# Attention with one copy of the keys, scores over half-height matmuls and causal zeros written behind the exponential

## What was changed

The keys are kept in one copy of 128 rows, two heads of 64. Every score matmul, in both passes, takes only the head's own 64 rows. The order of the rounds and of the tiles of maxima is by head now, with the heads of the maxima exchanged for odd pairs. In the causal stages the matmul that adds the mask is gone; POOL sets the causal zeros in the probabilities behind the exponential, and the value product waits for that. POOL's chain for the rows of maxima has four operations in place of six, and it writes the rows in place. The clearing of the keys at the start is gone.

```diff
...
-    k.kT = sb("kT", [P, KEY_BUFS, 2, N], BF16)
+    k.kT = sb("kT", [P, KEY_BUFS, N], BF16)
...
-                dve.memset(k.kT[:, :, :, :], 0.0)
...
         if causal:
             at = {0: 0, 1: 512, 3: 896, 2: 1024}
-            rounds = [[(j, 0, 0)] for j in range(2)] + [[(j, 1, 0), (j, 3, 384)] for j in range(2)]
-            rounds += [[(j, 2, 0)] for j in range(2)]
+            rounds = [r for j in range(2) for r in ([(j, 0, 0)], [(j, 1, 0), (j, 3, 384)], [(j, 2, 0)])]
             key_order = (0, 1, 3, 2)
+            max_order = [(t, j) for j in (1, 0) for t in range(NT)]
         else:
             at = {kt: 512 * kt for kt in range(NT)}
-            rounds = [[(j, kt, 0)] for kt in range(NT) for j in range(2)]
+            rounds = [[(j, kt, 0)] for half in range(2) for j in range(2) for kt in (2 * half, 2 * half + 1)]
             key_order = tuple(range(NT))
+            max_order = [(t, j) for half in range(2) for j in (1, 0) for t in (2 * half, 2 * half + 1)]
         R = len(rounds)
         PAIRS = H // 2
 
         def q_from(kt):
             return P * kt if causal else 0
+
+        def head_rows(j):
+            return slice(SLOT * j, SLOT * j + SLOT)
+
+        def max_tile(p, i):
+
+            t, j = max_order[i]
+            return t, j if p % 2 == 0 else 1 - j
...
             timed.append((max(first - 10.3, -2 + 4.5 * p), ("turn_max", p)))
-            timed += [(max(first - 9.3, -1 + 4.5 * p) + 0.8 * i, ("turn_max_out", p, i)) for i in range(3)]
-            timed += [(first + 2 * t + j, ("max", p, t, j)) for t in range(NT) for j in range(2)]
+            timed += [(max(first - 9.3, -1 + 4.5 * p) + 0.8 * i, ("turn_max_out", p, i)) for i in range(2)]
+            timed += [(first + i, ("max", p, i)) for i in range(2 * NT)]
             timed += [(first + 7.1, ("max_rows", p)), (first + 10.9, ("turn_q", p)), (first + 11.9, ("turn_q_out", p))]
             timed += [(first + START + r * 8 / R, ("score", p, r)) for r in range(R)]
+            timed += [(first + START + (r + 1) * 8 / R, ("select", p, r)) for r in range(R)]
...
-            timed += [(e + (1.5 if final else 2.3), ("av", g, kt)) for e, kt in zip(ends, key_order)]
+            behind = 2.0 if final and causal else 1.5 if final else 3.0 if causal else 2.3
+            timed += [(e + behind, ("av", g, kt)) for e, kt in zip(ends, key_order)]
...
                     wait_apart(max_read, max_read(b, 8 * (p + 1)))
-                    pool.tensor_copy(nm_hi[:, hs, :], rowmax[:, hs, :]).then_inc(max_part.sem, 1)
+                    pool.tensor_copy(rows(0), rowmax[:, hs, :]).then_inc(max_part.sem, 1)
                     pool.wait_ge(max_part.sem, max_part(b, 3 * p + 1))
-                    pool.tensor_tensor(nm_rest[:, hs, :], rowmax[:, hs, :], nm_hi[:, hs, :],
-                                       ALU.subtract).then_inc(max_part.sem, 1)
-                    pool.tensor_copy(rows(0), nm_hi[:, hs, :])
+                    pool.tensor_tensor(nm_rest[:, hs, :], rowmax[:, hs, :], rows(0), ALU.subtract).then_inc(max_part.sem, 1)
                     wait_apart(max_part, max_part(b, 3 * p + 2))
-                    pool.tensor_copy(nm_mid[:, hs, :], nm_rest[:, hs, :]).then_inc(max_part.sem, 1)
+                    pool.tensor_copy(rows(1), nm_rest[:, hs, :]).then_inc(max_part.sem, 1)
                     pool.wait_ge(max_part.sem, max_part(b, 3 * p + 3))
-                    pool.tensor_tensor(rows(2), nm_rest[:, hs, :], nm_mid[:, hs, :], ALU.subtract)
-                    pool.tensor_copy(rows(1), nm_mid[:, hs, :]).then_inc(max_rows.sem, 1)
+                    pool.tensor_tensor(rows(2), nm_rest[:, hs, :], rows(1), ALU.subtract).then_inc(max_rows.sem, 1)
+
+                def select_step(b, p, r):
+
+                    n, g = R * p + r, p // 2
+                    kts = [c[1] for c in rounds[r]]
+                    own = probs[:, g % 2, 2 * (p % 2) + rounds[r][0][0], :]
+                    blocks = own.rearrange("p (b c) -> p b c", c=P)
+                    first, last = at[kts[0]] // P, at[kts[-1]] // P
+                    own = blocks[:, first:last + 1:max(last - first, 1), :]
+                    pool.wait_ge(probs_sb.sem, probs_sb(b, n + 1))
+                    pool.affine_select(out=own, in_=own, compare_op=ALU.is_ge, fill=0.0, base=0,
+                                       pattern=[[0, len(kts)], [1, P]], channel_multiplier=-1).then_inc(causal_sb.sem, 1)
...
-                    own = slice(SLOT * (i - 1), SLOT * i)
-                    ins = act.copy(kT[own, p % KEY_BUFS, i - 1, :], TK[own, :])
-                    if i == 2:
-                        ins.then_inc(k_sb.sem, 1)
+                    act.copy(kT[:, p % KEY_BUFS, :], TK[:, :]).then_inc(k_sb.sem, 1)
...
-                def max_step(b, p, t, j):
-                    n = 8 * p + 2 * t + j
+                def max_step(b, p, i):
+                    n, (t, j) = 8 * p + i, max_tile(p, i)
...
+                    n, (t, j) = 8 * p + i, max_tile(p, i)
+                    if n == 0:
...
-                    n = 8 * p + 2 * t + j
                     if n >= 3:
                         pe.wait_ge(max_read.sem, max_read(b, n - 2))
-                    ins = pe.matmul(S1[n % 3][:, 0:keys(t)], qT_max[:, p % QUERY_BUFS, P * t:P * t + P],
-                                    kT[:, p % KEY_BUFS, j, 0:keys(t)], start=True, stop=True)
+                    ins = pe.matmul(S1[n % 3][:, 0:keys(t)], qT_max[head_rows(j), p % QUERY_BUFS, P * t:P * t + P],
+                                    kT[head_rows(j), p % KEY_BUFS, 0:keys(t)], start=True, stop=True)
                     ins.then_inc(max_ps.sem, 1)
...
                     for j, kt, col in rounds[r]:
                         w = N - q_from(kt)
                         out = S2[n % 3]
-                        ins = pe.matmul(out[:, col:col + w], kT[:, p % KEY_BUFS, j, P * kt:P * kt + P],
-                                        qT[:, buf, p % 2, q_from(kt):N], start=True, stop=not causal)
-                        if causal:
-                            ins = pe.matmul(out[:, col:col + P], k.identb[:, :], k.mask_kq[:, :],
-                                            start=False, stop=True)
+                        ins = pe.matmul(out[:, col:col + w], kT[head_rows(j), p % KEY_BUFS, P * kt:P * kt + P],
+                                        qT[head_rows(j), buf, p % 2, q_from(kt):N], start=True, stop=True)
                     ins.then_inc(score_ps.sem, 1)
 
                 def av_step(b, g, kt):
                     done = max(r for r in range(R) if kt in [c[1] for c in rounds[r]])
-                    pe.wait_ge(probs_sb.sem, probs_sb(b, R * (2 * g + 1) + done + 1))
+                    ready = causal_sb if causal else probs_sb
+                    pe.wait_ge(ready.sem, ready(b, R * (2 * g + 1) + done + 1))
...
```

More of the change, by code:

```diff
@@ L149, in open_buffers @@
     k.identb = sb("identb", [P, P], BF16)
-    k.mask_kq = sb("mask_kq", [P, P], BF16)
     k.mask_wide = sb("mask_wide", [P, N])
@@ L270, in make_masks @@
     pool.memset(k.mask_wide[:, :], 0.0).then_inc(k.masks_made, 1)
-    pool.memset(k.mask_kq[:, :], 0.0).then_inc(k.masks_made, 1)
-    pool.wait_ge(k.masks_made, 2)
+    pool.wait_ge(k.masks_made, 1)
     pool.affine_select(out=k.mask_wide[:, N - P:N], in_=k.mask_wide[:, N - P:N], compare_op=ALU.is_ge, fill=NEG,
                        base=0, pattern=[[-1, P]], channel_multiplier=1).then_inc(k.masks_ok, 1)
-    pool.affine_select(out=k.mask_kq[:, :], in_=k.mask_kq[:, :], compare_op=ALU.is_ge, fill=NEG,
-                       base=0, pattern=[[1, P]], channel_multiplier=-1).then_inc(k.masks_ok, 1)
     pool.memset(k.q_parts[:, :, :, 51:SLOT], 0.0).then_inc(k.masks_ok, 1)
-MASKS_OK = 4
+MASKS_OK = 3
 class MlaFold:
@@ L383, in attention @@
         nm_rest = sb("nm_rest", [P, H, NT])
-        nm_hi = sb("nm_hi", [P, H, NT], BF16)
-        nm_mid = sb("nm_mid", [P, H, NT], BF16)
         probs = sb("probs", [P, 2, 4, NT * N])
@@ L443, in attention @@
         score_ps = signal("score_ps", PAIRS * R)
+        causal_sb = signal("probs_causal", PAIRS * R)
         probs_sb = signal("probs_sb", PAIRS * R)
@@ L545, in _ @@
                     fold.pool(pool)
-                run(pool, {"max_rows": max_rows_step})
+                run(pool, {"max_rows": max_rows_step, **({"select": select_step} if causal else {})})
                 if causal:
@@ L788, in turn_max_step, with max_step @@
                         keep_clock(pe, k, bank[6], 8)
-                def max_step(b, p, t, j):
-                    if p == 0 and t == 0 and j == 0:
+                def max_step(b, p, i):
+                    n, (t, j) = 8 * p + i, max_tile(p, i)
+                    if n == 0:
                         pe.wait_ge(rest_sb.sem, rest_sb(b, NT))
                         pe.wait_ge(v_sb.sem, v_sb(b, NT))
-                    if t == 0 and j == 0:
+                    if i == 0:
                         pe.wait_ge(k_sb.sem, k_sb(b, p + 1))
```

(5 more changed lines are left out.)

## What the kernel has to compute

```python
def attention(x):                       # full, L0_attn
    q, k, v = split(x @ w_qkv)          # 16 heads, HD = 8
    attn = softmax(einsum('bhnd,bhmd->bhnm', q * scale, k))
    return einsum('bhnm,bhmd->bhnd', attn, v) @ w_proj + b_proj
...
def _mla(h, Wq, Wdkv, Wuk, Wuv, Wo):    # causal, L0_ffn, used twice
    q, c = h @ Wq, h @ Wdkv
    k, v = c @ Wuk, c @ Wuv
    scores = einsum('bqhd,bkhd->bhqk', q, k) / sqrt(hd)
    scores = where(tril(ones((S, S), bool)), scores, -1e9)
    return einsum('bhqk,bkhd->bqhd', softmax(scores), v) @ Wo
```

## Where the time went without the edit

| what | value |
|---|---|
| time before, median of 3 runs | 491.5 us (475.41 to 503.17) |
| profiled execution, own time | 477.12 us |
| its span on the slowest core | 475.3 us |
| PE busy | 427.2 us, 90% of the span |
| PEld busy | 267.1 us, 56% |
| DVE busy | 287.4 us, 60% |
| ACT busy | 229.5 us, 48% |
| POOL busy | 122.8 us, 26% |
| chain that ended last, by engine | PE 64%, DVE 16%, issue 7%, ACT 6%, POOL 4% |

### Profiler output for the unedited kernel

How to read it: one execution, slowest core, us unless ns; L and a number is a source line. 1 busy time by engine, 2 the same in 40 slices (tenths; PEclk the granted TensorE clock), 3 DMA queues, 4 the chain that set the end, 5 groups by cost and what they waited for, 6 DMA issues and landing times.

```text
span 475.3 us, 9087 instructions; the slowest of 8 cores (465.7 to 475.3 us)
## 1 busy us (share of the span) xinstructions
PE 427.2 (90%) x3153; PEld 267.1 (56%) x3153; DVE 287.4 (60%) x1090; ACT 229.5 (48%) x505; POOL 122.8 (26%) x309
## 2 busy tenths in 40 slices
PE   8978888999799999789889999999699999987796
PEld 4545444776334325455446767787577878662275
DVE  5866734239978826767634269434748484838832
ACT  2677653335588874678634340333262626250031
POOL 4121141711111121111330013400735252637000
PEclk9999999999999999999999995899898999998899
DMA  5820000000000000000007550000000000000000
GB/s 126 248 73 3 2 1 0 2 0 2 0 2 1 1 2 0 1 2 1 2 3 203 89 155 1 0 3 1 1 2 0 1 2 0 2 0 1 0 1 24
DMA packets 13949, 11.40 MB, mean 24 GB/s; under 512 B 1288, under 2 KB 12880, under 8 KB 13904
## 3 DMA queue, kind: packets, MB, share of 16 engines
q1 hardware_dynamic: 13216, 10.50, 8.7%
q10 hardware_dynamic: 688, 0.33, 0.3%
HBM read 10.56 MB, written 0.26 MB: 23 GB/s over the span
## 4 chain that ended last, share of the span: by engine, by line
PE 64%; DVE 16%; issue 7%; ACT 6%; POOL 4%; DMA 1%; DVEq 0%; POOLq 0%; ACTq 0%
PE bank L133 8%; PE bank L1159 6%; PE bank L835 6%; PE bank L1144 4%; PE bank L774 3%; DVE masked L707 3%; PE bank L820 3%; PE bank L2428 3%; PE bank L2393 3%; DVE att_rowmax L710 3%; PE bank L800 3%; PE bank L2356 2%; PE bank L764 2%; PE bank L1630 2%; PE bank L1534 1%
## 5 line engine op out<-in xcount | busy, mean ns | idle before, releaser
L133 PE MATMUL bank<-blank 128*128 128x512 bf16 x239 | 68.8, 410 | 4.6 <-DVE mosa_work L1412 3.8
L707 DVE CUSTOM_DVE_ANT_0 masked<-bank,mask_wide 128x128 bf16<-128x128 f32 (+3 forms) x128 | 57.3, 487 | 24.2 <-PE bank L800 23.3
L610 ACT ACTIVATE mla_probs<-bank 128x512 f32<-128x512 f32 (+1 forms) x96 | 48.0, 530 | 24.6 <-PE bank L823 23.3
L710 DVE TENSOR_REDUCE att_rowmax<-bank 128x1 f32<-128x512 f32 x64 | 40.6, 683 | 8.1 <-PE bank L800 8.1
L610 ACT ACTIVATE att_probs<-bank 128x512 f32<-128x512 f32 x64 | 35.0, 614 | 11.2 <-PE bank L820 11.0
L133 PEld LDWEIGHTS bank<-blank 128*128 128x128 bf16 x239 | 23.4, 108 | 26.6 <-DVE mosa_work L1412 7.5
L800 PE MATMUL bank<-attn_kT,mla_qT_max 128*128 128x128 bf16 (+3 forms) x128 | 34.4, 301 | 2.3 <-DVE mla_rowmax L707 1.4
L1159 PEld LDWEIGHTS bank<-expert_w,moe_hidden 128*128 128x128 f32 x256 | 30.6, 192 | 7.8 <-issue 5.7
L820 PE MATMUL bank<-mla_qT,attn_kT 128*128 128x512 bf16 (+3 forms) x128 | 33.5, 300 | 0.0
L1030 ACT ACTIVATE moe_hidden<-bank 128x512 f32<-128x512 f32 x32 | 17.2, 596 | 30.0 <-PE bank L1144 29.9
L1159 PE MATMUL bank<-expert_w,moe_hidden 128*128 128x128 f32 x256 | 31.0, 276 | 0.4 <-ACT moe_hidden L1030 0.4
(11 more groups left out here) (407 smaller groups left out, 881.6 us busy)
## 6 DMA issues: line engine op xcount, KB each, us to landing
mosa_w_qkv<-in_L_ffn_Wqkv SPq DMA_DIRECT2D x1, 1536.0 KB
expert_w<-in_L_ffn_w SPq DMA_DIRECT2D x1, 1024.0 KB, 8.4
add_wp<-in_L_attn_Wp SPq DMA_DIRECT2D x4, 256.0 KB, 6.6
add_w<-in_L_attn_W SPq DMA_DIRECT2D x4, 256.0 KB, 8.3
add_w<-in_L_attn_W SPq DMA_DIRECT2D x1, 1024.0 KB, 8.5
mosa_w_out<-in_L_ffn_Wo SPq DMA_DIRECT2D x1, 512.0 KB
add_wqk<-in_L_attn_Wq SPq DMA_DIRECT2D x1, 512.0 KB, 5.2
add_wqk<-in_L_attn_Wk SPq DMA_DIRECT2D x1, 512.0 KB, 6.0
```

The costliest lines, as they stand in the source:

```text
L133: pe.matmul(bank[:, :], k.blank[:, 0:P], k.blank[:, :], start=True, stop=True)
L610: act.activation(probs[:, g % 2, 2 * (p % 2) + j, at[kt]:at[kt] + w], S2[n % 3][:, 0:w], ACT.Exp).then_inc(probs_sb.sem, 1)
L707: dve.tensor_tensor_reduce(k.masked[:, n % 4, 0:keys(t)], S1[n % 3][:, 0:keys(t)], k.mask_wide[:, N - keys(t):N], 1.0, NEG, ALU.add, ALU.m ...
L710: dve.tensor_reduce(row, S1[n % 3][:, 0:keys(t)], AX.X, ALU.max).then_inc(max_read.sem, 1)
```

## On the chip

New time over old: 1.043, so slower.

The changed kernel takes 499.96 us (median of 4 runs, 498.45 to 511.66; one more took 532.48) beside 486.77 us for the kernel before (median of 4, 475.41 to 503.17). The ratio is 1.043, with a 95% interval of 1.025 to 1.062: it is slower.

What follows compares the result with a forecast made beforehand. TensorE, fed in order, was taken to bound all three attention stages, ScalarE close behind. Gains of 7 plus 5 us on TensorE and some 4 from ScalarE and the chain, less 3, took about 13 off 477: 464 us, 451 to 481.

Steps and rivals of the forecast that it cites:

- the sum of TensorE's time: Three attention stages: TensorE gains 7 plus 5 us, some 4 from ScalarE and shorter chain, less 3; about 13 us off.
- The term for matmuls side by side: Attention stages: scores and maxima on different 64-row halves run side by side, 0.2 us per pair net, 5 us gained.
- The way to slower that was named: Changes between 64-row and 128-row matmuls empty the array, lose weight-load overlap: 29 us over 24 pairs, 490 us; slower 0.15.
- 7 us for the mask matmuls: Causal stages: 128 mask matmuls go, at most 12 us of TensorE, counted as 7 because matmuls overlap.
- 4 for ScalarE and the chain: Attention stages: some 4 us gained from one key copy less per pair (13.9 us of ScalarE) and POOL's shorter maxima chain.
- 3 for the selects: Causal stages: 96 POOL selects, about 30 us, delay the value product and sometimes the maxima chain, costing perhaps 3 us.

## Looking back

### Why the prediction was wrong

**The main cause: half-height matmuls cost TensorE its clock.** The forecast was 464 us with 451 to 481; 499.96 was measured. The step that failed is the sum of TensorE's time: it took the full clock throughout and had no term for the granted clock. With half-height score matmuls the three attention stages run at a granted clock of 0.75 on the slowest core, where the kernel before had 1.00, that is at half clock (1.2 and not 2.4 GHz) for about half of the time, and take 202.7 us instead of 169.3. On core 0, which kept 0.78 to 0.90, they take 192.6 us. With the full heights and the two key copies put back and all else of the change kept, the clock on core 0 was 1.00 and its stages took 175.8 us; the fastest execution took 476.97 us, beside 477.2 for the kernel before on the same chip and 498.45 for the changed kernel. So on core 0 the half height accounts for 17 of 23.4 us (192.6 less 175.8, of 192.6 less 169.3). Held against the same 175.8 us, it is 27 of the 33.5 us on the slowest core, which had the low clock for longer.

It is not that TensorE had more idle time. The changed kernel on core 4, around its first fall (columns: stretch, its length, busy us and counts of PE, PEld, DVE, ACT and POOL, granted clock, DMA share, GB/s):

```profile
22.00:26.00 4.00, 2.57 (x20) 0.97 (x17) 2.85 (x14) 1.07 (x2) 0.87 (x4) 1.00 1.03 348
26.00:30.00 4.00, 2.71 (x22) 1.24 (x20) 2.68 (x14) 2.83 (x6) 1.43 (x7) 0.73 0.66 166
30.00:34.00 4.00, 3.51 (x19) 1.74 (x19) 1.89 (x8) 1.49 (x4) 1.17 (x5) 0.50 0.00 0
...
```

the kernel before on core 2 in the same stretch:

```profile
22.00:26.00 4.00, 2.85 (x27) 1.54 (x25) 2.76 (x14) 1.64 (x3) 1.10 (x6) 1.00 0.97 290
26.00:30.00 4.00, 2.79 (x27) 1.72 (x25) 2.52 (x13) 3.59 (x7) 1.10 (x6) 1.00 0.28 75
...
```

and the changed kernel with the full heights put back, on core 0:

```profile
22.00:26.00 4.00, 2.43 (x18) 1.22 (x18) 3.40 (x17) 2.42 (x5) 0.64 (x3) 1.00 0.71 192
26.00:30.00 4.00, 2.96 (x27) 1.76 (x27) 2.47 (x10) 2.98 (x8) 2.00 (x7) 1.00 0.00 1
...
```

TensorE is busy 2.57 and 2.71 of 4 us in the first, 2.85 and 2.79 in the second, and 2.43 and 2.96 in the third, which kept 1.00 for the whole stage. What differs between the first and the third is how many rows each score matmul takes, zeros included. The Trainium skill, "TensorE: Matmul & The Clock Gate", section What's actually happening, says that a monitor sets the clock by how busy the PE array has been. The busy time of these records does not show it: 2.43 of 4 us went with the full clock, and 2.57 of 4 us stood ahead of the fall.

**What half a clock costs.** The first step of the full stage, from one copy of the turned queries to the next, on core 4 of the changed kernel:

```profile
136.81:143.83 7.02, 6.54 (x27) 2.47 (x28) 5.46 (x11) 4.60 (x9) 0.87 (x4) 0.50 0.00 0
...
```

and on core 0 of the same execution:

```profile
131.94:137.68 5.74, 4.51 (x28) 1.69 (x28) 5.20 (x10) 4.29 (x9) 0.87 (x4) 0.97 0.00 0
...
```

7.02 us at half the clock, 5.74 at 0.97: 1.28 us for one pair of heads with the same instructions. Where both kernels had the full clock, half heights by themselves cost 0.1 to 0.2 us per causal pair (5.46 and 5.59 us against 5.38 and 5.39 with full heights) and gained in the full stage (7.98 against 8.64 us, and 5.81 against 6.61). Over 16 causal pairs, some 3 us are lost by the height alone, and 1.5 gained in the full stage, so my estimate is that the clock is about 15 of the 17 us on core 0, and about 25 of the 27 on the slowest core.

**The term for matmuls side by side** (5 us gained) had the right mechanism. Matmuls on the two halves start at the same time, and with neighbours on the same rows instead a step of the full stage took 8.84 us and not 7.98, both at the full clock. But against full heights the half heights gain some 1.5 us in the full stage and lose up to 3 in the causal ones, far less than the clock takes.

**The way to slower that was named**, draining between heights at 0.15 us for eight changes per pair, was real but not the cause. The prediction gives 490 us for it (its own terms, 477 less 13 and plus 29, make 493), and that this lies nearer to 499.96 than the forecast is luck. A change of height costs 0.1 us. That hurts where heights alternate: half heights alone, with the full-height masks between them, took 515.19 us, and its first two causal steps 5.73 and 6.02 us at the full clock, where the kernel before took 5.32 and 5.32. The changed kernel has no masks, and lost 0.1 to 0.2 us per causal pair.

**The other terms gained nothing.** The sum's 7 us for the mask matmuls, 4 for ScalarE and the chain, less 3 for the selects, should have left 8 us. With full heights and the order of before, so with only the selects and the shorter chain in place of the masks, the causal stages took 54.1 us, 1.2 to 1.5 longer than before. In the first of them TensorE's busy time fell from 45.8 to 43.3 us, but its weight loads waited 7.5 us for VectorE to read maxima, where it was 1.5: the masks had run in time that is now waited. The shorter chain still ends 1.21 us after its start, where it was 1.28, because each of its four dependent steps waits for the one before and the casts into place take 218 ns and not 190. From the 14 us that ScalarE saves with one key copy no run shows a gain: it waited 11.8 us for scores in the first causal stage before, and 24.4 in the changed kernel. The new order, which the sum held to be free, costs 3.5 us in the full stage (67.2 against 63.7 us with full heights). The selects and this order are the 6.5 us of the stages that are left with full heights (175.8 less 169.3).

What stays open: the price of the clock is separated from that of the half height by a few steps at either clock and by the estimate above, not by one run. Full-height matmuls on zeros, added to the changed kernel, brought the clock back to 0.97 to 1.00 on core 4, but cost as much as they gave back: the stages took 195.6 us. Why zeros in a full-height matmul keep the clock is not shown.

### What to carry to other kernels

Halving the height of matmuls to run two side by side brought the granted clock down here, from 1.00 to 0.75 on the slowest core, also for the transposes and value products around them: look at the clock row of the stage, not only at the sum of durations. Zeros in the other half of a full-height matmul were cheaper here than the half height (175.8 against 192.6 us on core 0). And work taken from TensorE gave no time back here where TensorE then waited for another engine's reads.

### What the runs showed of the hardware

With 64-row score matmuls the granted clock of an attention stage was 0.75 to 0.93, with 128-row ones 1.00 on core 0, though half of their rows are multiplied by zeros; full-height matmuls on zeros, added to the 64-row kernel, went with 0.97 to 1.00 on core 4. Two 64-row matmuls on different halves start together (both at 160.84 us). A change between 64-row and 128-row matmuls costs 0.1 us (0.26 us to the next start where equal heights take 0.17, and 0.16 where they take 0.05).
